# Experts stage: one product issued ahead of the gates' transposes; convolution and local attention in one block

## The diff under test

In the experts stage the first fill of the next batch is issued in front of the gates' transposes, in the slot before the one that it was in. The convolution no longer has a block: its five engine programs are handed to the first layer's local attention, and each engine runs them first, in the same block. Its four output banks are now the attention's banks for scores and outputs. The attention's first slot is put inside the convolution's last slots on GpSimd and ScalarE, the scaled tables on VectorE; semaphores stand where the block's end was.

```diff
@@ experts, TensorE
                 for s in SLOTS:
                     b, c, n, m = items(s)
-                    fill(n, 0)
                     fill(n, 1)
                     fill_act(n, 0)
...
                     fill(n, 8)
                     fill(n, 9)
                     fill_act(n, 4)
+                    fill(c, 0)
                     if c is not None:
                         pe.wait_ge(gt_ok.sem, gt_ok.at(c))
                         for t in range(TB):
@@ program
-            conv_stage(nc, sb, ps, steps, dict(locals()))
             env = dict(locals())
...
-                local_attention(nc, L, sbl, psl, steps, sems_a, env)
+                local_attention(nc, L, sbl, psl, steps, sems_a, env,
+                                (lambda ctx, banks: conv_stage(sb, steps, env, ctx, banks)) if L == 0 else None)
@@ conv_stage: the same programs, as functions of the engine; each slot begins with a call
+        for s in SLOTS:
+            within(s - NB)
...
+    return Lead(sync, scalar, gpsimd, vector, tensor, consts, filled, masks_ok, rot_in, t_ok, s_ok)
@@ local_attention
+        lead = leading(ctx, [SC[:, k, :, :].rearrange("p c k -> p (c k)") for k in range(2)] + [OP[:, k, :] for k in range(2)])\
+            if leading else None
@@ its GpSimd
+                        if lead and t == 0:
+                            pool.wait_ge(lead.stream.sem, lead.stream.at(b))
...
+                def within(late):
+                    if late == 2:
+                        slot(0)
+                if lead:
+                    lead.gpsimd(pool, within)
+                for n in SLOTS[1 if lead else 0:]:
+                    slot(n)
@@ its TensorE
+                if lead:
+                    lead.tensor(pe)
+                    pe.wait_ge(lead.consts.sem, 32)
...
+                        if lead and i == 0:
+                            pe.wait_ge(lead.masks_ok.sem, 1)
+                            pe.wait_ge(lead.normed.sem, lead.normed.at(NB - 1))
@@ its ScalarE
+                def within(late):
+                    if late == 4:
+                        act.wait_ge(lead.filled.sem, 1)
+                        slot(0)
@@ its VectorE
+                def within(late):
+                    if late == 3:
+                        dve.wait_ge(lead.rot_in.sem, 16)
+                        tables()
```

More of the change, by code:

```diff
@@ L316, in add, with conv_stage @@
         pool.tensor_tensor(xb, xb, self.T[n % 2][:, :, :], ALU.add).then_inc(self.x_ok.sem, 1)
-def conv_stage(nc, sb, ps, steps, env):
+Lead = namedtuple("Lead", "sync scalar gpsimd vector tensor consts filled masks_ok rot_in normed stream")
+def conv_stage(sb, steps, env, ctx, C):
     NB, X, S, x, filt, ident, mk, mhalf, ready = (
@@ L328, in conv_stage @@
     LOADS = [(0, 2), (2, 4), (4, NB // 2 + 2), (NB // 2 + 2, NB)]
[L329 to L451, removed]
-            @block.vector
-            def _(dve):
-                dve.memset(zero[:, :], 0.0).then_inc(zeroed.sem, 1)
-                for v in VN:
-                    dve.memset(v[:, :, :], 1.0)
-                dve.memset(KEYS[:, :, :, :], 0.0)
-                dve.memset(HT[:, 0:1], 0.0)
-                for a in SHB:
-                    dve.memset(a[0:1, 0, :], 0.0)
-                for s in SLOTS:
-                    a, b, c = items(s)
-                    u = s % 2
-                    for (lo, _), arrived in zip(LOADS, x_in):
-                        if a == lo:
-                            dve.wait_ge(arrived.sem, 16)
-                    if s:
-                        dve.wait_ge(stats.sem, stats.at(s - 1))
-                    settle(dve, ready)
-                    if a is not None:
-                        for t in range(TB):
-                            last = dve.bn_stats(st[:, 0, t, :], X[:, a * TB + t, :])
-                    if s == 0:
-                        dve.wait_ge(hank_in.sem, 16)
-                        for j in range(3):
-                            built = dve.tensor_copy(toep[:, j, :], hank[:, j * P:(j + 1) * P][:, ::-1])
-                        built.then_inc(toep_ok.sem, 1)
-                    if b is not None:
-                        dve.wait_ge(conv.sem, conv.at(b))
-                        settle(dve, ready)
-                        for t in range(TB):
-                            last = dve.bn_stats(st[:, 1, t, :], C[b % BANKS][:, t * P:(t + 1) * P])
-                    if c is not None:
-                        dve.wait_ge(x_ok.sem, x_ok.at(c))
-                        settle(dve, ready)
-                        for t in range(TB):
-                            last = dve.bn_stats(st[:, 2, t, :], X[:, c * TB + t, :])
-                    last.then_inc(stats.sem, 1)
-                    dve.wait_ge(stats.sem, stats.at(s, 1))
-                    if s >= 2:
-                        dve.wait_ge(shifted.sem, shifted.at(s - 2))
-                    settle(dve, ready)
-                    live = [k for k, n in enumerate((a, b, c)) if n is not None]
-                    for k in live:
-                        for t in range(TB):
-                            last = dve.bn_aggr(mv[u][:, k, t, :], st[:, k, t, :])
-                    last.then_inc(stats.sem, 1)
-                    dve.wait_ge(stats.sem, stats.at(s, 2))
-                    for lo, hi in groups(s):
-                        dve.tensor_scalar(nm[u][:, lo:hi, :], mv[u][:, lo:hi, :, 0], -1.0, None, ALU.mult)
-                        last = dve.tensor_scalar(ve[u][:, lo:hi, :], mv[u][:, lo:hi, :, 1], EPS, None, ALU.add)
-                    last.then_inc(stats.sem, 1)
-            @block.tensor
-            def _(pe):
-                pe.wait_ge(toep_ok.sem, 1)
-                for n in range(NB):
-                    pe.wait_ge(y_ok.sem, y_ok.at(n))
-                    if n >= BANKS:
-                        pe.wait_ge(t_ok.sem, t_ok.at(n - BANKS))
-                    for j in range(3):
-                        last = pe.matmul(C[n % BANKS][:, 0:(TB - j) * P], toep[:, j, :], Y[n % 2][:, j * P:SEQ],
-                                         start=(j == 0), stop=(j == 2), skip_group_check=True)
-                    last.then_inc(conv.sem, 1)
@@ new lines, in conv_stage @@
+    hank = sb("hankel", [P, 3 * P], ctx=ctx)
+    toep = sb("toeplitz", [P, 3, P], ctx=ctx)
+    zero = sb("zeros", [P, 1], ctx=ctx)
+    mkf = sb("masks_f32", [P, 6, P], ctx=ctx)
+    Y = [sb(f"conv_in{u}", [P, SEQ], ctx=ctx) for u in range(2)]
+    T = [sb(f"conv_normed{u}", [P, TB, D], ctx=ctx) for u in range(2)]
+    st = sb("stat_pieces", [P, 3, TB, 6], ctx=ctx)
+    mv = [sb(f"stat_mv{u}", [P, 3, TB, 2], ctx=ctx) for u in range(2)]
+    ve = [sb(f"stat_var{u}", [P, 3, TB], ctx=ctx) for u in range(2)]
@@ new lines, in conv_stage @@
+    nm = [sb(f"stat_neg_mean{u}", [P, 3, TB], ctx=ctx) for u in range(2)]
+    rs = [sb(f"stat_rstd{u}", [P, 3, TB], ctx=ctx) for u in range(2)]
+    sh = [sb(f"stat_shift{u}", [P, 3, TB], ctx=ctx) for u in range(2)]
+    consts, hank_in = steps("constants"), steps("hankel_in")
+    rot_in = env["rot_in"]
+    x_in = [steps(f"x_in{j}") for j in range(len(LOADS))]
+    zeroed, toep_ok, half_ok = steps("zeroed"), steps("toeplitz_built"), steps("half_set")
+    stats, rstd, shifted = steps("conv_stats", 3), steps("conv_rstd"), steps("conv_shifted")
@@ new lines, in conv_stage, with items, groups @@
+    y_ok, conv, t_ok, x_ok, s_ok = (
+        steps(n) for n in ("conv_in_ready", "conv_done", "conv_normed_ready", "x_updated", "stream_ready"))
+    filled, masks_ok = steps("layers_filled"), steps("masks_ok")
+    SLOTS = range(NB + LAG_C)
+    def items(s):
+        return [n if 0 <= n < NB else None for n in (s, s - LAG_B, s - LAG_C)]
+    def groups(s):
+        live = [k for k, n in enumerate(items(s)) if n is not None]
+        lo, hi = live[0], live[-1] + 1
+        if live == list(range(lo, hi)):
+            return [(lo, hi)]
+        return [(k, k + 1) for k in live]
@@ new lines, in conv_stage, with sync @@
+    flat = lambda a, lo, hi: a[:, lo:hi, :].rearrange("p k t -> p (k t)")
+    def sync(sp):
+        rows = bass.AP(filt.tensor, 1, [[1, P], [1, 3 * P]])
+        sp.dma_start(hank[:, :], rows).then_inc(hank_in.sem, 16)
+        for (lo, hi), arrived in list(zip(LOADS, x_in))[1:]:
+            sp.dma_start(X[:, lo * TB:hi * TB, :], x[lo:hi].rearrange("b (t p) d -> p (b t) d", p=P))\
+              .then_inc(arrived.sem, 16)
+        sp.dma_start(mkf[:, :, :], masks[0]).then_inc(consts.sem, 16)
+        sp.dma_start(ident[:, :], masks[1]).then_inc(consts.sem, 16)
+        sp.dma_start(rotc[:, :, :, :], rot).then_inc(rot_in.sem, 16)
+        env["load_attention"](sp, 0)
+        w_in = env["causal_in"]
+        sp.dma_start(env["wat_t"][:, :], wat).then_inc(w_in.sem, 16)
+        for k in range(2):
+            sp.dma_start(env["bqk"][:, k:k + 1], bat[k * D:(k + 1) * D].rearrange("(h r) -> r h", r=D2),
+                         allow_slow_non_contiguous=True)\
+              .then_inc(w_in.sem, 16)
```

(154 more changed lines are left out.)

## The computation

```python
x = x + ln(causal_conv(ln(x), filt))                 # 256 taps
x = x + ln(two_layers(ln(x), ...))                   # local attention (window 64, 8 heads) + feed-forward, twice
x = x + ln(causal_attention(ln(x), ...))             # 16 heads
x = x + ln(moe(ln(x), ...))

def moe(u, centroids, expert_biases, Wr, br, Ws, bs):
    s = softmax(einsum('bsd,ed->bse', u, centroids) + expert_biases)
    g_topk = s kept at its two largest of 16, zero elsewhere
    routed = einsum('bse,bseo->bso', g_topk, einsum('bsd,eod->bseo', u, Wr) + br)
    shared = (einsum('bsd,eod->bso', u, Ws) + sum(bs)) / 2
    return u + routed + shared
```

## Where the time went without the edit

| | us |
|---|---|
| time, median of 3 runs (lowest, highest) | 2521.82 (2521.67, 2523.83) |
| the profiled execution: its own time | 2527.89 |
| the profiled execution: its span | 2526.2 |
| PE busy | 2351.7 (93%) |
| DVE busy | 2079.8 (82%) |
| ACT busy | 1735.0 (69%) |
| POOL busy | 1397.6 (55%) |

### Profiler output for the unedited kernel

How to read it: one execution, slowest core, us unless ns; L and a number is a source line. 1 busy time by engine, 2 the same in 40 slices (tenths; PEclk the granted TensorE clock), 3 DMA queues, 4 the chain that set the end, 5 groups by cost and what they waited for, 6 DMA issues and landing times. The chain is left out here.

```text
span 2526.2 us, 61245 instructions
## 1 busy us (share of the span) xinstructions
PE 2351.7 (93%) x21440; PEld 1507.5 (60%) x21440; DVE 2079.8 (82%) x6003; ACT 1735.0 (69%) x4218; POOL 1397.6 (55%) x1516
## 2 busy tenths in 40 slices
PE   5599999999998999999999977999999999699997
PEld 2277777777565777777775644555555554455553
DVE  7688888888666888888887889788888885499997
ACT  6778778787555778787775674466666667366664
POOL 5777777777224777777764542233333334266655
PEclk8799999999999999999999998699999999799998
DMA  4011111111001111111110025122222220000000
GB/s 130 22 32 36 32 36 34 34 36 36 17 17 47 31 36 32 36 36 32 36 35 15 16 93 175 45 67 73 70 67 76 71 68 21 1 14 13 13 13 17
DMA packets 81189, 108.14 MB, mean 43 GB/s; under 512 B 31962, under 2 KB 57462, under 8 KB 76150
## 3 DMA queue, kind: packets, MB, share of 16 engines
q1 hardware_dynamic: 79846, 103.70, 15.6%
q10 hardware_dynamic: 1040, 0.52, 0.1%
HBM read 48.27 MB, written 16.78 MB: 26 GB/s over the span
## 5 line engine op out<-in xcount | busy, mean ns | idle before, releaser
L1522 DVE TENSOR_REDUCE maxima<-scores_a 128x1 f32<-128x512 f32 (+3 forms) x1024 | 430.3, 482 | 80.2 <-PE scores_a L1420 80.2
L1402 POOL TENSOR_SCALAR_AFFINE_SELECT probs_t<-probs_t 128x384 f32<-128x384 f32 (+1 forms) x512 | 196.8, 409 | 377.7 <-ACT probs_t L1504 377.7
L623 POOL TENSOR_TENSOR rnorm<-sumsq,mhalf 128x16 f32<-128x16 f32 x128 | 372.8, 2912 | 45.1 <-DVE sumsq L871 43.7
L1502 ACT ACTIVATE probs_t<-scores_b 128x1024 f32<-128x1024 f32 x256 | 262.2, 1024 | 174.1 <-PE scores_b L1468 174.0
L619 POOL TENSOR_TENSOR rot_a<-rot_a,rot_b 128x512 f32<-128x512 f32 x128 | 163.5, 1277 | 239.7 <-DVE rot_b L861 239.7
L1418 PE MATMUL scores_a<-k_stack,q_stack 72*128 72x512 bf16 (+3 forms) x1024 | 246.4, 317 | 5.7 <-PEq L1134 4.9
L615 POOL TENSOR_TENSOR rot_a<-rot_a,rot_b 128x512 f32<-128x512 f32 x128 | 216.3, 1690 | 0.0
L776 ACT ACTIVATE o_t<-o_ps 128x512 f32<-128x512 f32 x128 | 76.4, 597 | 189.4 <-PE o_ps L690 189.4
L1420 PE MATMUL scores_a<-mk 128*128 128x128 bf16 x1024 | 198.5, 229 | 0.0
L1468 PE MATMUL scores_b<-q_stack,k_stack 75*128 75x512 bf16 (+3 forms) x1024 | 188.3, 307 | 4.4 <-ACT probs_t L1502 4.2
L1433 PE MATMUL o_t_quad<-probs_t,values_quad 128*32 128x512 f32 (+3 forms) x2048 | 180.3, 448 | 2.6 <-POOL probs_t L1402 2.6
(11 more groups left out here) (214 smaller groups left out, 6652.0 us busy)
## 6 DMA issues: line engine op xcount, KB each, us to landing
vx<-v SPq DMA_DIRECT2D x256, 130.0 KB, 2.3
q_stack<-qk_split SPq DMA_DIRECT2D x96, 192.0 KB
k_stack<-qk_split SPq DMA_DIRECT2D x96, 192.0 KB
qk_split<-qk_parts SPq DMA_DIRECT2D x16, 768.0 KB, 3.6
out_dram<-out SPq DMA_DIRECT2D x16, 256.0 KB, 2.3
s_shifted<-S SPq DMA_DIRECT2D x32, 127.0 KB
wq<-in_L_ffn_wqkv SPq DMA_DIRECT2D x2, 768.0 KB, 5.4
q_stack<-neg_max_parts SPq DMA_DIRECT2D x96, 8.0 KB, 1.8
```

What stands on the lines that cost most here:

```text
L623: pool.tensor_tensor(rn[:, :], ss[:, :], mhalf[:, :], ALU.pow).then_inc(q["rn"].sem, 1)
L1402: pool.affine_select(diag, diag, [[0, n_], [1, P]], ALU.is_ge, 0.0, base=0, channel_multiplier=-1).then_inc(cut.sem, 1)
L1502: act.activation(PT[u][c][:, 0:1024], B[:, 0:1024], ACT.Exp).then_inc(ex.sem, 1)
L1522: last = dve.tensor_reduce(MX[g][:, hh % GH, i:i + 1], A[:, OFF[i]:OFF[i] + (i + 1) * P], AX, ALU.max)
```

## Timing with the edit

The edit cost 0.87% of the run time.

| | before | after |
|---|---|---|
| median of 5 runs, us (lowest, highest) | 2522.17 (2521.67, 2523.83) | 2543.42 (2540.53, 2553.07) |
| ratio after / before, 95% interval | | 1.0087 [1.0075, 1.0099] |
| the profiled execution: its own time | 2527.89 | 2543.42 |
| the profiled execution: its span | 2526.2 | 2541.7 |
| PE busy | 2351.7 | 2356.7 |

The account below looks back on a forecast made before the run. TensorE and VectorE together were taken to bound the experts stage, in a loop of 20.7 us per batch. Sum: 2521.8 + 11.5 (bank wait) - 3 (joined block) = 2530 us, range 2523 to 2535.

Parts of the forecast that it names:

- the bank and its delay: Experts stage: moved product waits 0.8 us for the seventh fill's PSUM bank, plus 0.94 us itself; transposes start 1.75 us later.
- 0.8 us stays in the loop: Experts-stage turn: 0.94 us is got back at the next slot's beginning, 0.8 us is not; +11 to +12 us in all.
- the joined block's 3 us: Convolution's tail: first attention tile runs beside it, second tile's copy comes about 100.5 instead of 103.26; 3 us gained once.
- the way to the other side: Experts stage: bank free before gates are done, 0.94 us leaves each of 15 turns; 2505 us; faster by over 0.2%: 0.08.

## Review

### Why the prediction was wrong

The main cause of the measured 21 us: the moved product waits for a PSUM bank that VectorE releases 0.8 us after the gates, and the gates' transposes stand behind it in TensorE's order. That delays every turn by 0.87 us (12.2 us in all) and lengthens TensorE's idle time, and behind nine of the longer idle times TensorE's clock fell, at 1.6 us each (14.4 us). The two make 26.6 us; from the first gates to the end the changed kernel took 370.1 us, against 343.6 us with the joined block alone. Putting nothing but this wait into the kernel before took it from 2520.7 to 2542.0 us; with the product's move alone it took 2545.8 us, and with the joined block alone 2518.7 us.

**Right: the bank and its delay.** The forecast said that the product is not free in the idle time, as its bank is released by the third of the twelve sums that VectorE issues behind the gates; that the transposes start 1.75 us later; and that 0.8 us a turn stay in the loop between the two engines. The transposes' start moved from 0.35 to 2.08 us behind the start of the gates reduction. The turns went from 20.73 to 21.60 us, +0.87 us, and 14 of them make 12.2 us, where 11 to 12 us were forecast. When VectorE's four sums were put ahead of the gates, so that the bank was free in time, the turn was 20.91 us and the kernel took 2524.9 us.

**Wrong: "0.8 us stays in the loop" as the whole price of the wait.** The sum took every TensorE duration as it was before and left out what a longer idle time does to the clock. The wait made the idle time 2.37 us instead of 1.60 us. Behind nine of the 13 such idle times the granted clock was 0.50 for about 3.4 us (1.2 instead of 2.4 GHz), and these turns took 1.6 us more (23.2 us instead of 21.6 us). Nine times 1.6 us are 14.4 us, more than the delay itself. A filler matmul of 1.02 us, put into the idle time so that 1.51 us of it were left, took the lower clock out of all turns of the traced execution behind the first gates and left the 0.87 us: the kernel took 2533.5 us, 12 us over the one before where the changed kernel was 21 us over it. The traced execution took 2530.80 us, so the 2530 us that was forecast is about what the changed kernel would take without the falls of the clock.

The Trainium skill, in "TensorE: Matmul & The Clock Gate", section "HAM oscillation — how this bites in real kernels", tells of a kernel whose waits between bursts of matmuls put TensorE back to its lower clock again and again. The trace agrees in part: it happens here too, at 1.6 us each time, but in nine of 15 turns and not in all, and behind idle times of 2.37 us, where the page puts its kernel's waits at about 3 to 5 us. The same page's "What's actually happening" gives the clock two levels; the trace agrees, as whole slices of 1 us inside a fall show 0.50 and those outside 1.00.

**Right: the joined block's 3 us.** Letting the first attention tile run beside the convolution's tail was worth 2.7 us (ratio 0.9989 [0.9979, 0.9999]). ScalarE did wait for the first tile's products before its last two stream batches, as forecast. The second tile's copy was put at about 100.5 us and came at 98.8 us (103.3 us before), so the gain near it, 4.4 us, was larger than forecast; by the experts stage, 3.0 us were left between the trace with the joined block alone and the one with the product's move alone.

**Not tested as it stood: the way to the other side.** The forecast said that with the bank free early, 0.94 us a turn would leave the loop and the time would be 2505 us. No run had the bank free at no cost. With four of VectorE's sums ahead of the gates the bank was free, but the gates came about 1.06 us later (four sums at 0.265 us), and the turn still grew by only 0.18 us: some 0.9 us a turn were gained and given back.

The forecast's range, 2523 to 2535 us, held no case in which the clock moved. Slower was right, and for the cause named; more than half of what the wait cost was not foreseen.

### What to carry to other kernels

Idle time of an engine that runs in order can be used only by work whose every wait ends inside it; look up, in the other engine's program, where the releasing instruction stands relative to the end of the idle time. Where a change lengthens a repeated idle time of TensorE, price the clock as well as the wait: look at the granted clock behind the present idle times, and put a range over the case where it falls in some or all turns. A matmul whose result nobody reads can tell the two costs apart, and can be worth its place; here leaving the product where it was is worth more (2518.7 us against 2533.5 us).

### What the hardware showed that was not expected

- The lower clock follows one idle time and not the next, with the same work and the same idle time around them. Behind idle times of 2.37 or 2.38 us it came in 9 of 13 turns of the changed kernel, 7 of 13 with the product's move alone and 7 of 13 with the wait alone; it came in none of the traced turns with 1.60 us (before the change and with the joined block alone), 1.51 us (with the filler) or 1.77 us (with VectorE's sums first), 13 turns in each. What chooses the turn stays open.
- A fall starts while TensorE is already working again: in a turn of the changed kernel the idle time ends at 2306.22 us, the granted clock is still 1.00 until then and 0.50 in the slices from 2307.20 to 2310.20 us.
- The lower clock can last much longer than in these turns, with TensorE busy, and its length differs between executions where the program is the same: at the start of causal attention it was 0.50 for about 61 us in the trace of the kernel before and for about 48 us in that of the changed kernel. That goes with some 7 us more in the first trace. Whether this is what sets other executions of one kernel apart no trace shows.
- More work made a kernel faster: 15 extra matmuls of 1.02 us in the idle time go with about 9 us less (21.3 us over the kernel before against 12.1 us over it).
